# One decoder layer on one core: the patch table stored block by block, with new engine orders

## The edit

The store of the patch table, one wait for all 13 blocks and three DMAs, becomes 13 waits and 27 DMAs: as soon as block `k` is whole, its rows are stored. The gathers wait for all 27. `FIRST_HOT` goes from 136 to 0. The slots, lags and `HOT` counts are new numbers, and a new table `MOVES` takes single steps out of an engine's sorted list and puts each right behind another step.

```diff
-TURNS = [10, 10, 10, 13, 7, 8, 13, 8, 11, 10, 9, 11, 10, 11, 11, 45]
+TURNS = [10, 10, 10, 13, 7, 8, 13, 8, 11, 10, 9, 11, 10, 11, 11, 43]
...
- 'gather': 12.5,
- 'top': 2.8}
+ 'gather': 12.9,
+ 'top': 3.0}
...
-FIRST_HOT = 136
+FIRST_HOT = 0
 
 HOT = {'fold_w': [0],
- 'turn_w': [0, 5, 0, 25],
+ 'turn_w': [0, 12, 1, 25],
  'centre': [0],
- 'turn_x': [0, 8, 1, 0],
- 'proj': [34, 0, 0, 10],
- 'score': [0, 13, 0, 0, 0, 0, 0, 0, 0, 0, 0, 1, 0, 0, 0, 0],
- 'turn_p': [0, 8, 0, 0, 4, 0, 0, 0, 0, 4, 0, 0, 0, 0, 0, 4]}
-
-BEHIND = [47, 56, 51, 46, 38, 36, 31, 25, 21, 17, 11, 9, 2, 0, 0, 1]
+ 'turn_x': [0, 8, 5, 0],
+ 'proj': [35, 0, 0, 13],
+ 'score': [15, 13, 4, 0, 0, 0, 0, 0, 15, 0, 0, 2, 0, 0, 0, 0],
+ 'turn_p': [0, 17, 0, 0, 0, 0, 0, 0, 0, 0, 1, 0, 0, 0, 0, 0]}
+
+MOVES = {'PE': [[('turn_w', 3, 0), ('fold_b', 0, 0)], [('fold_b', 1, 0), ('turn_w', 3, 0)],
...
+ 'DVE': [[('turn_x', 1, 0), ('square', 0, 3)], [('proj', 1, 0), ('xstat', 9, 0)],
...
+         [('fix', 0, 10), ('pv', 4, 0)], [('fix', 0, 11), ('score', 6, 1)],
...
+BEHIND = [50, 56, 51, 46, 38, 36, 31, 25, 23, 17, 11, 9, 2, 0, 0, 2]
...
-def in_order(plan, lag):
-
-    return [step for _, step in sorted(plan, key=lambda p: p[0] + lag.get(CLASS.get(p[1][0], p[1][0]), 0))]
+def in_order(plan, eng):
+
+    lag = LAG[eng]
+    steps = [step for _, step in sorted(plan, key=lambda p: p[0] + lag.get(CLASS.get(p[1][0], p[1][0]), 0))]
+    for step, behind in MOVES[eng]:
+        steps.remove(step)
+        steps.insert(steps.index(behind) + 1, step)
+    return steps
...
-            sp.wait_ge(patch_whole, PER)
-            for p0, p1 in WIDE:
-                sp.dma_start(table[p0 * PER:p1 * PER, :].rearrange("(p k) d -> p k d", k=PER),
-                             CT[p0:p1, :, 0:D]).then_inc(table_stored, 16)
-            sp.dma_start(table[FULL * PER:NPATCH, :].rearrange("(p k) d -> p k d", k=REST),
-                         CT[FULL:PP, 0:REST, 0:D]).then_inc(table_stored, 16)
+            table_rows = table[0:FULL * PER, :].rearrange("(p k) d -> p k d", k=PER)
+            for k in range(PER):
+                sp.wait_ge(patch_whole, k + 1)
+                for p0, p1 in WIDE:
+                    sp.dma_start(table_rows[p0:p1, k, :], CT[p0:p1, k, 0:D]).then_inc(table_stored, 16)
+                if k == REST - 1:
+                    sp.dma_start(table[FULL * PER:NPATCH, :].rearrange("(p k) d -> p k d", k=REST),
+                                 CT[FULL:PP, 0:REST, 0:D]).then_inc(table_stored, 16)
...
                 elif kind == "gather":
-                    pool.wait_ge(table_stored, 48)
+                    pool.wait_ge(table_stored, 16 * (2 * PER + 1))
```

More of the change, by code:

```diff
@@ L25 @@
 T_BANKS = 2
-TURNS = [10, 10, 10, 13, 7, 8, 13, 8, 11, 10, 9, 11, 10, 11, 11, 45]
[L29 to L32, removed]
+TURNS = [10, 10, 10, 13, 7, 8, 13, 8, 11, 10, 9, 11, 10, 11, 11, 43]
+AT = {'score': [0, 1, 1, 3],
+ 'exp': [6.4, 6.9, 8.5, 8.6],
+ 'turn_p': [11.2, 12.6, 14.2, 15.9],
+ 'pv': [14.9, 16.2, 18.3, 19],
  'attn_out': 18.4,
@@ L42 @@
  'store': 36.6,
- 'gather': 12.5,
- 'top': 2.8}
[L46 to L52, removed]
+ 'gather': 12.9,
+ 'top': 3.0}
+AT_FIRST = {'score': [4], 'top': 5.9, 'exp': [9.1], 'turn_p': [14.5], 'pv': [22.1], 'attn_out': 24.6}
+HEAD = [-52.6, -52.2, -52.1, -49.3, -43.5, -46.0, -41.1, -42.5, -36.8, -42.1, -35.6, -32.7, -30.1, -23.1,
+ -22.4, -20.0, -23.9, -21.2, -18.9, -16.2, -14.0, -39.0, -28.1, -23.5, -19.4, -20.3, -23.5, -15.0,
+ -4.1, -2.7, -1.5999999999999996, 3.5, -17.6, -9.5, -5.6, 1.6]
+LAG = {'PE': {'S': 0, 'T': 0.2, 'pv': 0, 'turn_y': -0.2, 'h': 0.2, 'turn_q': 0.6, 'ffn': 0},
  'ACT': {'S': -0.4,
@@ L57 @@
          'turn_y': -0.8,
-         'z': 0.6,
-         'turn_q': 0.5,
+         'z': 0.3,
+         'turn_q': -0.2,
          'ffn': 0,
          'square': 0,
-         'weigh': -0.1},
+         'weigh': -0.5},
  'DVE': {'S': -0.3,
@@ L65 @@
          'N': 0.0,
-         'top': 1.2,
+         'top': 0.0,
          'turn_y': -0.1,
@@ L71 @@
          'fix': 7.4,
-         'quant_k': 0.3},
+         'quant_k': 0},
  'POOL': {'N': 0,
           'xn': 0,
-          'square': -0.1,
+          'square': -0.2,
           'bits': 0,
           'store': 0.5,
-          'fix': -0.3,
-          'quant_k': -0.1,
-          'patch': -0.6,
+          'fix': 0,
+          'quant_k': 0,
+          'patch': -0.1,
           'gather': -0.7}}
@@ new lines @@
+MOVES = {'PE': [[('turn_w', 3, 0), ('fold_b', 0, 0)], [('fold_b', 1, 0), ('turn_w', 3, 0)],
+        [('ends_sum', 0, 0), ('proj', 1, 2)], [('turn_p', 0, 0), ('xn', 8, 0)],
+        [('proj', 1, 3), ('run', 0, 0)], [('turn_x', 2, 0), ('proj', 1, 5)],
+        [('ends_count', 0, 0), ('run', 0, 11)], [('seam', 0, 0), ('xn', 15, 0)],
+        [('ends_rank', 0, 0), ('fix', 0, 2)], [('turn_x', 3, 1), ('turn_x', 3, 0)],
+        [('score', 4, 0), ('fix', 0, 4)], [('turn_p', 3, 0), ('fix', 0, 5)],
+        [('proj', 3, 0), ('score', 4, 1)], [('score', 5, 0), ('attn_out', 2, 0)],
+        [('score', 5, 1), ('fix', 0, 8)], [('pv', 3, 0), ('score', 5, 1)],
+        [('proj', 3, 2), ('proj', 3, 1)], [('proj', 3, 3), ('proj', 3, 2)],
+        [('pv', 5, 1), ('pv', 5, 0)], [('attn_out', 5, 0), ('turn_p', 6, 1)],
+        [('pv', 6, 1), ('pv', 6, 0)], [('score', 8, 0), ('attn_out', 6, 0)],
+        [('turn_p', 7, 0), ('bits', 0, 0)], [('pv', 7, 1), ('turn_y', 1, 0)],
+        [('turn_p', 8, 2), ('turn_p', 8, 1)], [('pv', 8, 0), ('turn_p', 8, 2)],
+        [('h', 2, 0), ('x2', 2, 0)], [('turn_p', 9, 0), ('turn_q', 1, 0)],
+        [('turn_p', 9, 1), ('h', 3, 0)], [('turn_q', 2, 0), ('pv', 9, 0)],
+        [('pv', 9, 1), ('turn_q', 2, 0)], [('exp', 10, 1), ('exp', 10, 0)],
+        [('bits', 4, 0), ('score', 11, 2)], [('h', 5, 0), ('x2', 5, 0)],
+        [('turn_p', 10, 2), ('pv', 10, 0)], [('turn_q', 4, 0), ('gather', 8, 0)],
+        [('turn_y', 7, 0), ('patch', 7, 0)], [('turn_p', 11, 0), ('turn_y', 7, 0)],
+        [('turn_p', 11, 1), ('attn_out', 10, 0)], [('turn_q', 5, 0), ('score', 12, 2)],
+        [('bits', 7, 0), ('gather', 10, 0)], [('turn_p', 11, 2), ('turn_q', 6, 0)],
+        [('pv', 11, 0), ('turn_p', 11, 2)], [('pv', 11, 1), ('exp', 12, 1)],
+        [('pv', 11, 2), ('pv', 11, 1)], [('ffn', 6, 0), ('x2', 8, 0)], [('h', 8, 0), ('ffn', 6, 0)],
+        [('score', 13, 0), ('attn_out', 11, 0)], [('bits', 8, 0), ('z', 8, 0)],
+        [('turn_p', 12, 1), ('turn_p', 12, 0)], [('turn_p', 12, 2), ('score', 13, 3)],
+        [('pv', 12, 0), ('turn_p', 12, 2)], [('turn_q', 8, 0), ('turn_y', 10, 0)],
+        [('turn_p', 12, 3), ('gather', 12, 0)], [('pv', 12, 1), ('turn_p', 12, 3)],
+        [('h', 10, 0), ('x2', 10, 0)], [('pv', 12, 3), ('ffn', 8, 0)],
+        [('turn_p', 13, 0), ('pv', 12, 3)], [('score', 14, 0), ('patch', 11, 0)],
+        [('turn_p', 13, 1), ('turn_y', 11, 0)], [('score', 14, 1), ('turn_p', 13, 1)],
+        [('score', 14, 3), ('score', 14, 2)], [('x2', 11, 0), ('score', 14, 3)],
+        [('turn_p', 13, 2), ('gather', 13, 0)], [('top', 14, 0), ('store', 9, 0)],
+        [('z', 11, 0), ('pv', 13, 0)], [('pv', 13, 2), ('pv', 13, 1)],
+        [('score', 15, 0), ('pv', 13, 3)], [('turn_p', 14, 0), ('exp', 14, 3)],
+        [('turn_p', 14, 1), ('turn_p', 14, 0)], [('score', 15, 1), ('turn_p', 14, 1)],
+        [('score', 15, 2), ('bits', 12, 0)], [('ffn', 11, 0), ('top', 15, 0)],
+        [('turn_p', 14, 3), ('pv', 14, 0)], [('turn_p', 15, 0), ('exp', 15, 3)],
+        [('turn_p', 15, 2), ('store', 13, 0)], [('pv', 15, 0), ('turn_p', 15, 2)],
+        [('pv', 15, 2), ('pv', 15, 1)]],
+ 'ACT': [[('turn_x', 1, 1), ('turn_x', 1, 0)], [('square', 0, 7), ('square', 0, 6)],
+         [('weigh', 0, 0), ('ends_add', 0, 0)], [('weigh', 0, 1), ('run', 0, 2)],
+         [('run', 0, 3), ('weigh', 0, 1)], [('turn_x', 2, 1), ('run', 0, 3)],
+         [('proj', 2, 2), ('proj', 2, 1)], [('exp', 7, 0), ('top', 7, 0)],
+         [('z', 3, 0), ('pv', 9, 0)], [('turn_q', 4, 0), ('bits', 5, 0)],
+         [('turn_p', 12, 2), ('patch', 10, 0)], [('exp', 14, 3), ('patch', 13, 0)],
+         [('exp', 15, 0), ('x2', 13, 0)], [('turn_p', 15, 0), ('exp', 15, 3)]],
+ 'DVE': [[('turn_x', 1, 0), ('square', 0, 3)], [('proj', 1, 0), ('xstat', 9, 0)],
+         [('ends_limb', 0, 0), ('square', 0, 9)], [('exp', 1, 0), ('turn_x', 2, 0)],
+         [('attn_out', 0, 0), ('pv', 0, 0)], [('ends_place', 0, 0), ('weigh', 0, 7)],
+         [('run', 0, 3), ('ends_place', 0, 0)], [('xstat', 12, 0), ('run', 0, 3)],
+         [('ends_hot', 0, 0), ('xstat', 12, 0)], [('xstat', 13, 0), ('weigh', 0, 12)],
+         [('run', 0, 4), ('xstat', 13, 0)], [('xstat', 14, 0), ('run', 0, 4)],
+         [('score', 2, 0), ('xstat', 14, 0)], [('run', 0, 5), ('proj', 2, 0)],
+         [('run', 0, 6), ('xstat', 15, 0)], [('turn_p', 1, 0), ('run', 0, 7)],
+         [('run', 0, 8), ('turn_p', 1, 0)], [('xroot', 3, 0), ('proj', 2, 3)],
+         [('run', 0, 9), ('xn', 12, 0)], [('run', 0, 10), ('run', 0, 9)],
```

(45 more changed lines are left out.)

## The program it belongs to

```python
# x (1, 2048, 256), ctx (1, 1601, 512), lens (1, 1601), all float32 but lens (int32)
def layer(x, ctx, lens, p):
    # 1: causal attention, one head of 256
    n = layernorm(x)
    Q, K, V = (n @ W.T + b for W, b in (p.q, p.k, p.v))
    x = x + softmax(where(causal, Q @ K.T / 16, -inf)) @ V
    # 2: "depool": a table of 1601 rows, one of which is added to each row of x
    h = rmsnorm(layernorm(x), g_res) @ W_in.T + b_in
    u = rmsnorm(ctx, g_init)[..., :256]           # 1601 x 256
    depool[t] = exp(-dt) * depool[t-1] + b * u[t]   # a scan over all 1601 rows
    plug = clip(cumsum(boundary(cumsum(lens) - 1)) - 1, 0, 1600)   # 2048 indices
    x = x + depool[plug] + h
    # 3: FFN with 8-bit rounding of both sides
    z = bf16(layernorm(x))
    return x + (fp8(z / s_in) @ fp8(kernel / s_k) * s_in * s_k + ffn_b)
```

## Baseline

| what | before |
|---|---|
| time, median of 3 runs | 239.71 us (238.33 to 240.64) |
| the profiled execution | 237.99 us, span 236.3 us |
| mean granted TensorE clock | 0.918 |
| PE busy | 200.4 us (85%) |
| DVE busy | 172.9 us (73%) |
| POOL busy | 144.1 us (61%) |
| the 136 `FIRST_HOT` matmuls on PE (L776) | from 1.06 us, for 10.37 us |
| next on PE: `fold_b` (L819), then 25 `keep_hot` matmuls (L781) | 11.27 us, 12.13 us |
| first `proj` matmul on PE | 21.41 us |
| the 13 `fix` additions on POOL (L632) | 0.74 us each, 75.4 to 94.6 us |
| PE's last `pv` ends, span ends | 223.4 us, 236.3 us |

### Profiler output for the unedited kernel

How to read it: one execution, slowest core, us unless ns; L and a number is a source line. 1 busy time by engine, 2 the same in 40 slices (tenths; PEclk the granted TensorE clock), 3 DMA queues, 4 the chain that set the end, 5 groups by cost and what they waited for, 6 DMA issues and landing times.

```text
span 236.3 us, 4717 instructions
## 1 busy us (share of the span) xinstructions
PE 200.4 (85%) x1477; PEld 178.6 (76%) x1477; DVE 172.9 (73%) x537; ACT 112.5 (48%) x255; POOL 144.1 (61%) x245
## 2 busy tenths in 40 slices
PE   8999929693789999980899999899999999999821
PEld 8998817692669998870799788798979899798810
DVE  2645469468969988605648899989899788877663
ACT  2434776987075355203524354473445734656221
POOL 8461359991323674034844889888887957938540
PEclk9999985798579999997599999999999999999985
DMA  5999810000000000720110011011101100100100
GB/s 157 321 322 251 98 53 1 3 0 0 0 0 3 1 1 3 232 67 1 47 44 3 25 44 44 25 44 46 47 22 47 46 24 26 37 29 25 44 22 22
DMA packets 10143, 13.17 MB, mean 56 GB/s; under 512 B 1994, under 2 KB 9483, under 8 KB 9996
## 3 DMA queue, kind: packets, MB, share of 16 engines
q1 hardware_dynamic: 8200, 10.51, 16.6%
q0 software_dynamic: 832, 2.10, 2.7%
q10 hardware_dynamic: 1088, 0.27, 0.6%
HBM read 9.14 MB, written 3.74 MB: 55 GB/s over the span
## 4 chain that ended last, share of the span: by engine, by line
PE 42%; DVE 12%; issue 8%; POOL 5%; ACT 2%; DMA 1%; SPq 1%; POOLq 0%; DVEq 0%; ACTq 0%
PE O_B L785 6%; PE O_B L786 6%; PE O_B L787 5%; PE S_B L785 4%; PE S_B L787 4%; PE S_B L786 4%; PE T_B L888 4%; PE Q_B L935 1%; DVE CT L985 1%; DVE stats L966 1%; DVE SC L1059 1%; PE Y_B L785 1%; DVE CT L1116 1%; DMA patch_table<-CT 1%; DVE X L1075 1%
## 5 line engine op out<-in xcount | busy, mean ns | idle before, releaser
L785 PE MATMUL O_B<-V,PT_h 128*128 128x258 f32 x136 | 41.5, 305 | 0.5 <-issue 0.4
L786 PE MATMUL O_B<-V,PT_h 128*128 128x258 f32 x136 | 39.5, 291 | 0.0
L787 PE MATMUL O_B<-V,PT_l 128*128 128x258 f32 x136 | 39.1, 288 | 0.0
L715 ACT ACTIVATE PT_h<-T_B 128x512 fp32r<-128x512 f32 (+3 forms) x40 | 21.1, 532 | 23.7 <-PE T_B L888 23.2
L785 PE MATMUL S_B<-XT_h,GT_h 128*128 128x512 f32 (+3 forms) x80 | 31.5, 394 | 0.0
L787 PE MATMUL S_B<-XT_h,GT_l 128*128 128x512 f32 (+3 forms) x80 | 29.6, 370 | 0.0
L786 PE MATMUL S_B<-XT_l,GT_h 128*128 128x512 f32 (+3 forms) x80 | 29.6, 369 | 0.0
L1059 DVE TENSOR_SCALAR_CACHE_REDUCE SC<-S_B,row_term 128x512 f32<-128x512 f32 (+3 forms) x40 | 26.3, 665 | 2.2 <-PE S_B L880 1.1
L785 PEld LDWEIGHTS O_B<-V,PT_h 128*128 128x128 f32 x136 | 26.7, 196 | 1.3 <-DVE PT_l L1036 0.6
L1036 DVE TENSOR_TENSOR PT_l<-T_B,PT_h 128x512 fp32r<-128x512 f32 (+3 forms) x40 | 24.0, 600 | 4.8 <-ACT PT_h L715 4.5
L787 PEld LDWEIGHTS O_B<-V,PT_l 128*128 128x128 f32 x136 | 26.9, 198 | 0.0
(11 more groups left out here) (192 smaller groups left out, 539.3 us busy)
## 6 DMA issues: line engine op xcount, KB each, us to landing
CT<-in_ctx_dram SPq DMA_DIRECT2D x1, 2912.0 KB
out_dram<-X SPq DMA_DIRECT2D x16, 128.0 KB, 1.7
X<-in_x_dram SPq DMA_DIRECT2D x3, 512.0 KB, 7.9
patch_table<-CT SPq DMA_DIRECT2D x1, 1456.0 KB
X<-in_x_dram SPq DMA_DIRECT2D x4, 128.0 KB, 3.0
CT<-in_ctx_dram SPq DMA_DIRECT2D x1, 286.0 KB
SC<-in_L_attn_Wq_dram ACTq DMA_DIRECT2D x1, 256.0 KB, 5.2
SC<-in_L_attn_Wk_dram SPq DMA_DIRECT2D x1, 256.0 KB, 5.2
```

Source lines behind the costliest of these rows:

```text
L715: act.activation(PT_h[:, k % PT_SLOTS, 0:w], T_B[n % T_BANKS][:, 0:w], ACT.Copy).then_inc(t_high, 1)
L785: pe.matmul(ps, st_h, mv_h, start=first, stop=False)
L786: pe.matmul(ps, st_h, mv_l, start=False, stop=False)
L787: return pe.matmul(ps, st_l, mv_h, start=False, stop=last)
```

## Forecast, written ahead of the run

TensorE was taken to bound the kernel from 119 to 224 us, so delays ahead are paid in full. 239.7 less 7 us for the stop and 2 us for the clock gave 230.7 us, range 226.5 to 236 us.

## Timing with the edit

The edit saved 5.6% of the run time.

| what | before | after |
|---|---|---|
| time, median | 240.18 us (4 runs, 238.33 to 242.85) | 226.01 us (4 runs, 225.88 to 226.38) |
| ratio to before | | 0.9437, 95% interval 0.9378 to 0.9496 |
| span of the profiled execution | 236.3 us | 224.1 us |
| mean granted TensorE clock | 0.918 | 0.965 |
| PE, DVE, POOL busy | 200.4, 172.9, 144.1 us | 191.3, 172.0, 144.2 us |

A forecast was written before the change was run, and what follows sets the result against it.

The forecast's parts named there:

- the store of the table: At the stop before the first gather: storing blocks during the fix steps takes about 5.8 us off the stop.
- the store's term: Behind the last fix: one block of about 124 KB left, two issues, some 3.5 us in place of 9.3 us.
- The rest of the stop: TensorE at the first turn_q: tile 0's gather about 3 units later removes most of what remains, 7 us in all.
- The clock: The 6 us behind the stop at half clock: about half of 5.7 us comes back, 2.9 us, counted as 2 us.
- The constant matmuls up front: At the head, ending at 11.4 us: without them TensorE's next work may start sooner but colder, counted as nothing.
- The step that failed: New orders elsewhere: counted as nothing, TensorE being nearly full behind 119 us and the last tile's chain (13 us) kept.
- The feared way out: Up to 28 us, about 9 us of work at half clock, and an equal stop before 105 us: about 241.7 us.

## Looking back

### Why the time fell by 14 us where 9 us were forecast

**The main cause: the store of the table.** It was forecast that storing the table block by block would shorten the stop behind the last `fix` step (GpSimd's last additions to the table), where GpSimd waits for the table to land and TensorE stands behind it. It did. With nothing but the new store in the old kernel the time was 231.78 us in place of 239.63 us; with the old store in the changed kernel it was 233.26 us in place of 226.01 us. So by the medians the store is worth 7 to 8 us with either set of orders, more than half of the whole; the interval of the first of these runs allows 4.4 to 8.8 us. The traces show where: from the end of the last `fix` to the start of the first gather it takes 9.2 to 9.3 us in all four kernels with three large stores at the end, and 2.8 us in all four with the stores by block.

**The size of the store's term.** Forecast were 3.5 us in place of 9.3 us, which is twice the 1.7 us that a store of the output takes to land. Measured were 2.8 us: issuing the last two stores takes 0.73 us together, and 2.0 us after that the gather starts, so their landings overlap and are paid once. The Trainium skill ("DMA: Bandwidth & Descriptors", section on the anatomy of one DMA) puts a DMA at about 2.0 us plus its bytes at 436 GB/s, a fit made for GpSimd's path. By that an estimate for 112 KB is 2.3 us, and for the whole table as one DMA, 1.64 MB, 5.8 us. The traces here, for stores that SyncE issues, agree in kind, with 2.8 us, and not in size for the large one, with 9.3 us, of which issuing its three stores takes 3.5 us.

**The rest of the stop.** It was argued that tile 0's gather, three units later in the plan, would take away the rest of TensorE's 7.8 us. That step was hardly needed: with the old orders and the new store TensorE already stood only 1.4 us, and with the new orders 0.7 us. The new orders do shorten the stop where it is long: with the old store they bring it from 7.8 us to 5.3 us.

**The clock.** 2 us were counted for the half clock behind the stop. With the new store alone the clock stayed at 1.00, and the way from the first gather to the last tile's last `pv` fell from 119.5 us to 117.5 us. That fits the 2 us, but two executions of the old stop differ by 0.9 us in the same stretch, and keeping TensorE busy through the stop with 110 unused matmuls gained only 0.4% (ratio 0.9961, 0.9924 to 0.9998), with the clock falling a little later. The share of the clock alone stays open between 0 and 2 us.

**The constant matmuls up front.** Counted as nothing, and nothing was found: without them the old kernel measured 1.0009 times itself (0.9966 to 1.0051), and the changed kernel with them put back had spans of 223.6 to 225.6 us against 224.1 to 224.6 us without. Without them TensorE begins its first fold at 7.0 to 7.7 us in place of 10.0 to 11.3 us but works at half rate, and its first projection starts at 19.8 to 22.8 us against 20.1 to 21.4 us with them. What slack there was behind it is mostly ScalarE's: in seven of eight executions it then stood 1.3 to 4.3 us until ctx had landed. In the profiled execution of the changed kernel, the one whose first projection came at 22.8 us, it did not stand at all, so that slack can run out.

**The step that failed: the new orders.** "The new orders elsewhere I also count as nothing, since TensorE is nearly full behind 119 us." By the medians they were worth 5.8 us (226.01 us against 231.78 us for the old orders with the same store), and this is why 226.0 us lies below the range of 226.5 to 236 us. The argument looked at the wrong stretch. Behind 119 us TensorE is full, and it is full from 70 to 95 us too, but from 30 to 70 us it isn't. Windows of the old kernel with the new store alone, and then of the changed kernel (in this order: length; busy PE, PEld, DVE, ACT, POOL; clock; DMA share; GB/s):

```profile
30.00:70.00 40.00, 25.52 (x141) 21.36 (x141) 29.34 (x91) 26.32 (x72) 24.98 (x36) 0.74 0.04 11
70.00:95.00 25.00, 23.80 (x175) 22.02 (x176) 23.02 (x74) 12.22 (x30) 12.61 (x20) 1.00 0.22 63
```

```profile
30.00:70.00 40.00, 29.75 (x219) 24.90 (x218) 33.20 (x101) 28.53 (x79) 26.44 (x38) 0.91 0.02 7
70.00:95.00 25.00, 24.61 (x181) 22.66 (x180) 22.63 (x73) 12.58 (x31) 14.16 (x23) 1.00 0.23 67
```

Between 30 and 70 us TensorE stands 14.5 us in the first and 10.3 us in the second, and its mean clock is 0.74 and 0.91. Most of the gain shows up ahead of the first gather: from the first `square` (ScalarE's first step on ctx) to the last `fix` it took 64.5 us with the old orders in four kernels, and 61.0 to 61.1 us with the new ones in three. About 1 to 2 us of it are gained before the first `weigh`, the next step of that chain on ScalarE (from the first `square` to it: 20.1 to 20.9 us with the old orders, 18.8 to 19.2 us with the new), the rest behind it. From the gather to the last tile the orders gained another 1.7 us (117.47 to 115.81 us), so that the two stretches together give 5.2 us of the 5.8 us.

One of the places can be named. Waits from 28 to 72 us, before and after:

```profile
POOL SC L642 <- DVE SC L1152: 3.5, 1, 3.5
ACT XN L704 <- POOL shift L616: 7.7, 2, 7.5
```

```profile
POOL SC L738 <- DVE SC L1248: 0.8, 1, 0.8
ACT XN L800 <- POOL shift L712: 2.8, 1, 2.8
```

GpSimd stood 3.5 us (3.5 to 6.2 us in the four kernels with the old orders) at a step of the weights' rounding, `quant_k`, with the work on ctx and the next group's norm behind it in its list; with the new orders it stands 0.8 us in all three. ScalarE's wait for that norm falls with it, from 7.5 to 8.2 us to 2.8 us. With the table of moves emptied and the new slots kept, these waits were 3.2 and 6.9 us, the way to the last `fix` took 67.6 us and the kernel 232.92 us: without the moves the new slots show no gain.

What the runs do not settle is how much of this is the order of the steps and how much is TensorE's clock. The change also puts more constant matmuls at the head of steps (154 in place of 112 on record), and the clock from 30 to 70 us rose with it; but with the moves emptied and the same 154 matmuls TensorE stood 10.5 us there, as little as in the changed kernel, and its clock was 0.72. No run took the new orders with the old counts. Which of the moves bring the gain was not tried either.

**The feared way out**, that folds and first projections at half clock would cost 9 us, did not come: the first projection starts at 19.8 to 22.8 us without the constant matmuls and at 20.1 to 21.4 us with them, and the times can't be told apart. Nor did a stop of that size open elsewhere: between 28 and 72 us TensorE's longest stand is 3.4 us in the changed kernel, where it was 4.5 us.

### What to carry to other kernels

When a large store or load stands between a producer that works in blocks and a consumer that needs all of it, issue each block as it is made: here that left 2.8 us of 9.3 us, for 24 more DMAs, of which only the last two were still waited for. A wait in the fixed list of one engine (GpSimd at the gather) stops the others behind it, so price it by the stand of the bounding engine. And before new orders are counted as nothing, look at every stretch for what bounds it: a full TensorE in the second half says nothing about standing time in the first.

### What the runs showed that was not expected

TensorE's granted clock in the windows reads 1.00 from the first microsecond on in both kernels, yet without the constant matmuls the first work runs at half rate. Timelines of TensorE, the same 25 constant matmuls and the transposes behind them, first before and then after, and a window of after:

```profile
12.13 1.55 PE L781 MATMUL T_B<-onesb 128*128 128x128 bf16 x25
13.53 0.61 PE L832 MATMUL T_B<-identf,SC 128*128 128x128 f32 x4
```

```profile
9.35 2.83 PE L877 MATMUL T_B<-onesb 128*128 128x128 bf16 x25
11.97 1.06 PE L928 MATMUL T_B<-identf,SC 128*128 128x128 f32 x4
...
8.00:16.00 8.00, 8.00 (x51) 8.00 (x52) 2.69 (x8) 3.07 (x6) 3.70 (x7) 1.00 1.13 299
```

The 25 matmuls take 2.83 us in place of 1.55 us, and the fold's matmuls behind them (`WT_h`, 128x256) start 0.21 us apart in place of 0.12 us. So at the start of an execution the column is no evidence, and the durations are. The Trainium skill ("TensorE: Matmul & The Clock Gate", part 1) says that the throttled clock is the default and activity releases it; the durations agree.

Also not expected: the landing of ctx, behind the same loads in every kernel, moved between 30.2 and 32.4 us from execution to execution. How much of that scatter reaches the end is not shown. It is larger than any effect of the constant matmuls seen here, which is why columns counted from the first step on ctx told more than spans.
